# A state-space (Mamba) stage in an audio tower: B·dt·x of five of the 16 states made by GpSimd, their decay put to PSUM by ScalarE, and dt's two halves projected at different states

### What does this kernel compute?

```python
xc = depthwise causal conv of 4 taps over xin, plus conv_b;  xact = silu(xc)
x_dbl = xact @ x_proj_w.T          # 8 columns of dt's rank, 16 of B, 16 of C
dt = softplus(dt_low @ dt_proj_w.T + dt_proj_b);  A = -exp(A_log)
def step(h, t):                    # h: 256 channels x 16 states
    dA  = exp(dt_t[:, :, None] * A[None])
    dBx = (dt_t * x_t)[:, :, None] * B_t[:, None, :]
    h = h * dA + dBx
    y = einsum('bds,bs->bd', h, C_t)
y = (ys + xact * D) * silu(z);  out = y @ out_proj_w.T
```

### What does the change do?

Five of the 16 states, `POOLED` = 2, 4, 7, 10 and 12, are handled in another way:

- GpSimd makes their B·dt·x, into the SBUF buffer `da[h][n % 4]` where the decay used to be. It does so for state n + 2 after its two hc of state n.
- Their decay goes into the PSUM bank `dbx[h]` where the product used to be. ScalarE writes it, and has to wait until the scan before it in that half has read the bank.
- Their row B is spread into `c_all`, not `b_all`, after y_adds(n - 3) in TensorE's order (`pooled_row`), and ScalarE copies it to a new buffer `b_kept` behind the work of state n - 2. `c_all` thus carries 21 rows for a tile, not 16, one after the other.
- For all states ScalarE's copy of C moves from behind the second exponential to between the two.
- dt's two halves, both projected at state 12 before, are projected at 12 and at 13.
- The thresholds of the semaphores follow from that; GpSimd waits at its start for the zero columns.

The scan of such a state reads decay from PSUM and the driving term from SBUF; for the other eleven states it is the other way round, as before.

```diff
--- before.py
+++ after.py
@@ -681,6 +681,7 @@
         da = [[sb(f"da{h}{n}", [H, 2, L + 1]) for n in range(4)] for h in HV]
         state = [sb(f"state{n}", [H, 2, L + 1]) for n in range(4)]
         c_kept = [sb(f"c{n}", [H, W2]) for n in range(2)]
+        b_kept = sb("b_kept", [H, W2])
         hc = [sb(f"hc{n}", [H, W2]) for n in range(8)]
         y = [sb(f"y{h}", [H, W2]) for h in HV]
         psum = lambda n: ctx.enter_context(nc.psum_tensor(f"ma_ps_{n}", [128, 512], F32))
@@ -700,7 +701,7 @@
             "conv", "xact", "z", "gate", "bc_sum", "split", "dtr_sum", "dtr", "dt_sum", "abs", "exp",
             "log", "relu", "dt", "dtx",
 
-            "b", "c", "c_kept", "da", "dbx", "scan", "hc", "y_add", "paired",
+            "b", "c", "c_kept", "made", "da", "dbx", "scan", "hc", "y_add", "paired",
 
             "y_skip", "y", "out", "added")}
         block = ctx.enter_context(nc.Block())
@@ -709,6 +710,27 @@
 
         PAIRED = (5,)
         NPAIR = 2 * len(PAIRED)
+
+        POOLED = (2, 4, 7, 10, 12)
+        NPOOL = 2 * len(POOLED)
+        N_DBX = NS - NPOOL
+        N_SPREAD = DS + len(POOLED)
+
+        def products_of(n):
+
+            return 2 * sum(m not in POOLED for m in range(n))
+
+        def pooled_of(n):
+
+            return 2 * sum(m in POOLED for m in range(n))
+
+        def place_of_c(n):
+
+            return n + sum(m in POOLED for m in range(2, n + 2))
+
+        def place_of_b(n):
+
+            return place_of_c(n - 2) + 1
 
         def run(eng, tile):
 
@@ -770,7 +792,7 @@
                 return {4: lambda: conv_part(t, 0, (0, 1), first), 5: lambda: conv_part(t, 0, (2, 3), first),
                         6: lambda: conv_part(t, 1, (0, 1), first), 7: lambda: conv_part(t, 1, (2, 3), first),
                         8: lambda: (z_half(t, 0), z_half(t, 1)), 9: lambda: bc_rows(t, q),
-                        10: lambda: dt_rank(t, q), 12: lambda: (dt_half(t, 0), dt_half(t, 1))}
+                        10: lambda: dt_rank(t, q), 12: lambda: dt_half(t, 0), 13: lambda: dt_half(t, 1)}
 
             def output(t):
                 pe.wait_ge(s["y"], 2 * (t + 1))
@@ -789,13 +811,20 @@
                 def rows(n):
                     if n == 0:
                         pe.wait_ge(s["split"], 4 * (t + 1))
-                    pe.wait_ge(s["dbx"], done + 2 * n)
-                    pe.matmul(b_all[:, 0:W2], k.select[:, n:n + 1].to_broadcast([128, 128]),
-                              bc[u][:, :], start=True, stop=True).then_inc(s["b"], 1)
-                    pe.wait_ge(s["c_kept"], states + n)
+                    if n not in POOLED:
+                        pe.wait_ge(s["dbx"], t * N_DBX + products_of(n))
+                        pe.matmul(b_all[:, 0:W2], k.select[:, n:n + 1].to_broadcast([128, 128]),
+                                  bc[u][:, :], start=True, stop=True).then_inc(s["b"], 1)
+                    pe.wait_ge(s["c_kept"], t * N_SPREAD + place_of_c(n))
                     pe.matmul(c_all[:, 0:W2],
                               k.select[:, DS + n:DS + n + 1].to_broadcast([128, 128]),
                               bc[u][:, :], start=True, stop=True).then_inc(s["c"], 1)
+
+                def pooled_row(n):
+                    if n in POOLED:
+                        pe.wait_ge(s["c_kept"], t * N_SPREAD + place_of_b(n))
+                        pe.matmul(c_all[:, 0:W2], k.select[:, n:n + 1].to_broadcast([128, 128]),
+                                  bc[u][:, :], start=True, stop=True).then_inc(s["c"], 1)
 
                 def y_adds(n):
                     if n == 0:
@@ -811,6 +840,7 @@
                             .then_inc(s["y_add"], 2 if n - 1 in PAIRED else 1)
 
                 rows(0)
+                pooled_row(2)
                 for n in range(DS):
                     if n + 1 < DS:
                         rows(n + 1)
@@ -820,6 +850,7 @@
                         output(t - 1)
                     if n:
                         y_adds(n - 1)
+                    pooled_row(n + 3)
                 y_adds(DS - 1)
 
             run(pe, tile)
@@ -882,13 +913,22 @@
                 act.wait_ge(s["dt"], 2 * (t + 1))
                 for n in range(DS):
                     for h in HV:
-                        act.wait_ge(s["scan"], done + 2 * n - 7 + h if n >= 4 else done)
-                        act.activation(da[h][n % 4][:, :, 1:L + 1], two(dt[u][h][:, :]), ACT.Exp,
+                        if n in POOLED:
+                            act.wait_ge(s["scan"], done + 2 * n - 1 + h)
+                        else:
+                            act.wait_ge(s["scan"], done + 2 * n - 7 + h if n >= 4 else done)
+                        decay = dbx[h] if n in POOLED else da[h][n % 4]
+                        act.activation(decay[:, :, 1:L + 1], two(dt[u][h][:, :]), ACT.Exp,
                                        scale=a[:, h, n:n + 1]).then_inc(s["da"], 1)
-                    act.wait_ge(s["c"], states + n + 1)
-                    act.wait_ge(s["hc"], done + 2 * (n - 1) if n >= 2 else done)
-                    act.activation(c_kept[n % 2][:, :], c_all[:, 0:W2], ACT.Copy)\
-                        .then_inc(s["c_kept"], 1)
+                        if h == 0:
+                            act.wait_ge(s["c"], t * N_SPREAD + place_of_c(n) + 1)
+                            act.wait_ge(s["hc"], done + 2 * (n - 1) if n >= 2 else done)
+                            act.activation(c_kept[n % 2][:, :], c_all[:, 0:W2], ACT.Copy)\
+                                .then_inc(s["c_kept"], 1)
+                    if n + 2 in POOLED:
+                        act.wait_ge(s["c"], t * N_SPREAD + place_of_b(n + 2) + 1)
+                        act.wait_ge(s["made"], t * NPOOL + pooled_of(n + 2))
+                        act.activation(b_kept[:, :], c_all[:, 0:W2], ACT.Copy).then_inc(s["c_kept"], 1)
                     if n in steps:
                         steps[n]()
 
@@ -896,10 +936,12 @@
 
         @block.gpsimd
         def _(pool):
+            pool.wait_ge(pads, N_PADS)
+
             def tile(t, u, before, more):
-                done, states = t * NS, t * DS
+                done = t * NS
                 for n in range(DS):
-                    pool.wait_ge(s["c_kept"], states + n + 1)
+                    pool.wait_ge(s["c_kept"], t * N_SPREAD + place_of_c(n) + 1)
                     for h in HV:
                         m = 2 * n + h
                         pool.wait_ge(s["scan"], done + m + 1)
@@ -912,6 +954,13 @@
                             pool.wait_ge(s["hc"], done + m + 1)
                             pool.tensor_tensor(hc[m % 8][:, :], hc[m % 8][:, :], hc[(m - 2) % 8][:, :],
                                                ALU.add).then_inc(s["paired"], 1)
+                    if n + 2 in POOLED:
+                        pool.wait_ge(s["c_kept"], t * N_SPREAD + place_of_b(n + 2) + 1)
+                        pool.wait_ge(s["dtx"], 2 * (t + 1))
+                        for h in HV:
+                            pool.wait_ge(s["scan"], done + 2 * (n + 2) - 7 + h if n >= 2 else done)
+                            pool.tensor_tensor(da[h][(n + 2) % 4][:, :, 1:L + 1], two(b_kept[:, :]),
+                                               two(dtx[u][h][:, :]), ALU.mult).then_inc(s["made"], 1)
 
             run(pool, tile)
 
@@ -984,15 +1033,20 @@
                 for n in range(DS):
                     for h in HV:
                         m = 2 * n + h
-                        dve.wait_ge(s["b"], states + n + 1)
-                        dve.wait_ge(s["scan"], done + m - 1 if m >= 2 else done)
-                        dve.tensor_tensor(dbx[h][:, :, 1:L + 1], two(b_all[:, 0:W2]), two(dtx[u][h][:, :]),
-                                          ALU.mult).then_inc(s["dbx"], 1)
-                        dve.wait_ge(s["dbx"], done + m + 1)
+                        if n in POOLED:
+                            dve.wait_ge(s["made"], t * NPOOL + pooled_of(n) + h + 1)
+                            decay, driven = dbx[h], da[h][n % 4][:, :, :]
+                        else:
+                            dve.wait_ge(s["b"], t * N_DBX // 2 + products_of(n) // 2 + 1)
+                            dve.wait_ge(s["scan"], done + m - 1 if m >= 2 else done)
+                            dve.tensor_tensor(dbx[h][:, :, 1:L + 1], two(b_all[:, 0:W2]), two(dtx[u][h][:, :]),
+                                              ALU.mult).then_inc(s["dbx"], 1)
+                            dve.wait_ge(s["dbx"], t * N_DBX + products_of(n) + h + 1)
+                            decay, driven = da[h][n % 4][:, :, :], dbx[h]
                         dve.wait_ge(s["da"], done + m + 1)
                         dve.wait_ge(s["hc"], done + m - 3 if m >= 4 else done)
-                        dve.tensor_tensor_scan(line(state[m % 4][:, :, :]), line(da[h][n % 4][:, :, :]),
-                                               line(dbx[h]), 0.0, ALU.mult, ALU.add).then_inc(s["scan"], 1)
```

(2 more changed lines are left out.)

### What does the profiler show before the change?

The page is one execution under the profiler, slowest core; times in us unless marked ns, Lnnn a source line. Parts: engine busy times, 40 slices in busy tenths (PEclk is TensorE's granted clock), DMA queues, the critical chain, the costliest instruction groups (busy, mean ns, idle before and its releaser), DMA issues. The chain is left out here.

```text
span 3073.7 us, 43978 instructions
## 1 busy us (share of the span) xinstructions
PE 2422.8 (79%) x16426; PEld 1407.0 (46%) x16426; DVE 2118.2 (69%) x4507; ACT 1209.8 (39%) x1941; POOL 654.5 (21%) x632
## 2 busy tenths in 40 slices
PE   6757777777659999977888888777688888876598
PEld 2232222222234444335666666543466666665343
DVE  2347888888946777748888888612788888883332
ACT  4555444545423222243444444234343443441332
POOL 0004555555500000022222222101322222220000
PEclk9878888888879999988888988778798989986699
DMA  1000000000010000002222222210122222220000
GB/s 34 1 9 1 0 0 0 1 0 1 0 42 0 0 1 0 26 11 42 42 39 40 36 39 42 39 25 1 32 42 43 43 42 43 43 41 12 16 1 27
DMA packets 280817, 65.88 MB, mean 21 GB/s; under 512 B 272968, under 2 KB 274464, under 8 KB 280224
## 3 DMA queue, kind: packets, MB, share of 16 engines
q1 hardware_dynamic: 280608, 63.09, 11.0%
HBM read 44.20 MB, written 18.86 MB: 21 GB/s over the span
## 5 line engine op out<-in xcount | busy, mean ns | idle before, releaser
L907 POOL TENSOR_TENSOR ma_hc<-ma_state,ma_c 128x508 f32<-128x508 f32 x256 | 302.1, 1183 | 370.9 <-DVE ma_state L994 186.2
L2079 DVE TENSOR_TENSOR fw_lane_x<-fw_lane_x,fw_lane_p 128x126 f32<-128x126 f32 (+22 forms) x992 | 330.6, 333 | 34.0
L994 DVE TENSOR_TENSOR_SCAN ma_state<-ma_da,ma_ps_dbx 128x510 f32<-128x510 f32 x256 | 311.5, 1217 | 32.6 <-issue 24.1
L2075 DVE TENSOR_TENSOR fw_lane_p<-fw_lane_a,fw_lane_x 128x126 f32<-128x126 f32 (+22 forms) x992 | 273.5, 276 | 29.6
L1658 PE MATMUL fw_p<-fw_w,fw_xs 128*127 128x512 f32 (+1 forms) x512 | 238.2, 600 | 54.0 <-DVE fw_qk L2059 26.3
L809 PE MATMUL ma_ps_y<-ma_hc,const 128*128 128x508 f32 x480 | 257.1, 662 | 8.4 <-POOL ma_hc L907 8.4
L989 DVE TENSOR_TENSOR ma_ps_dbx<-ma_ps_b,ma_dtx 128x508 f32<-128x508 f32 x256 | 172.8, 675 | 39.6 <-PE ma_ps_b L793 39.1
L1094 ACT ACTIVATE ex_sig<-ex_gate,ex_gate_scaled 128x508 f32<-128x508 f32 x128 | 87.5, 683 | 271.2 <-PE ex_gate L1064 271.2
L886 ACT ACTIVATE ma_da<-ma_dt,ma_a 128x508 f32<-128x508 f32 x256 | 168.6, 708 | 39.3 <-DVE ma_dt L946 39.2
L793 PE MATMUL ma_ps_b<-ma_bc,select 128*128 128x508 bf16 x128 | 55.7, 435 | 146.5 <-DVE ma_ps_dbx L989 143.1
L1620 POOL TENSOR_TENSOR fw_qk<-fw_qk,fw_masks 128x512 f32<-128x512 f32 x64 | 82.4, 1289 | 403.2 <-ACT fw_qk L1914 403.2
(11 more groups left out here) (304 smaller groups left out, 4898.4 us busy)
## 6 DMA issues: line engine op xcount, KB each, us to landing
fw_lane_a<-fw_a_dram SPq DMA_DIRECT2D x64, 256.0 KB, 4.1
fw_a_dram<-fw_a_t SPq DMA_DIRECT2D x128, 64.0 KB, 2.1
fw_x_dram<-fw_lane_x SPq DMA_DIRECT2D x64, 128.0 KB, 2.9
fw_x_rows<-fw_x_dram SPq DMA_DIRECT2D x128, 64.0 KB, 3.2
fw_x_t<-fw_x_dram SPq DMA_DIRECT2D x128, 64.0 KB, 2.7
x_in<-in_x SPq DMA_DIRECT2D x4, 512.0 KB
ex_gate_up<-in_gate_up SPq DMA_DIRECT2D x1, 2048.0 KB
out<-h SPq DMA_DIRECT2D x1, 2032.0 KB, 6.2
```

What stands on the lines that cost most here:

```text
L907: pool.tensor_tensor(two(hc[m % 8][:, :]), state[m % 4][:, :, 1:L + 1], two(c_kept[n % 2][:, :]), ALU.mult).then_inc(s["hc"], 1)
L994: dve.tensor_tensor_scan(line(state[m % 4][:, :, :]), line(da[h][n % 4][:, :, :]), line(dbx[h]), 0.0, ALU.mult, ALU.add).then_inc(s["scan" ...
L2075: dve.tensor_tensor(p, lane_a[:, j:j + 1, j + 1:BLOCK].to_broadcast(shape), lane_x[:, 0:shape[1], j:j + 1].to_broadcast(shape), ALU.mult)\
L2079: dve.tensor_tensor(below, below, p, ALU.subtract).then_inc(inverted[j], 1)
```

### How long did it take before?

| quantity | value |
|---|---|
| median of the runs shown | 3078.03 us (3 runs, 3076.59 to 3078.49) |
| profiled execution: its time | 3075.59 us |
| profiled execution: its span, first to last instruction | 3073.7 us |
| mean granted TensorE clock | 0.865 of full speed |
| scans of the stage (L994) | 256, the first at 246.6 us, the last at 853.8 us |

### Faster or slower?

Change in run time: -1.3%.

The changed kernel takes 3037.84 us (median of 4 runs, 3034.83 to 3040.74) against 3077.31 for the kernel before in the same set of runs: ratio 0.9874, 95% interval 0.9862 to 0.9887, so 35 to 42 us less. A second set of runs on another chip gave 0.9893 (0.9877 to 0.9909). Two sets of one kernel may thus differ by some 6 us. The changed kernel did not run on the chip of the first four experiments, so these are set against it by their ratios to the kernel before; the run of the changed kernel once more and the three behind it shared a chip.

What follows compares the result with a forecast made beforehand. VectorE was taken to set the pace. Seven periods 3.47 us shorter (24.3) plus 5.0 in the last tile make 29.3 us: 3075.59 to 3046.3, with 2.44 to the median 3048.7 us; range 3026 to 3066.

Steps and rivals of the forecast that it cites:

- 7.0 us a tile removed: VectorE: ten products a tile, each 0.70 us of its queue, go; 56 us in all if no wait grows.
- The wait at (9,0), 6.1 + 1.3 = 7.4 us: VectorE before state 9's first scan: 6.1 us where it was 3.4, plus 1.3 for z at TensorE's lower clock.
- The walk: One tile followed step by step through the engines, times counted from its first product, 0.05 to 0.1 us for each signal.
- The slow clock: TensorE at 1.2 against 2.4 GHz where it was idle before: 1.3 us added at z, 1.05 at dt.
- State 11, 0.8 + 0.45 us: States 9 to 13: slow records and ScalarE's copy of row B 12 delay exponential (11,0); waits 0.8 + 0.45, before 1.09.
- The wait at (14,0), 3.1 + 1.05 us: Before state 14's first scan: dt's second half behind row B 14, 3.1 us instead of 3.99, plus 1.05 for lower clock.
- the swapped scan: Pooled states' scan on VectorE: 1.22 us taken, bounds 1.13 and 1.22 + 0.48; rival 0.48 slower, 3087 us; slower 0.07.
- The period: Time from one tile to the next: 75.15 us, 3.47 less than 78.62.
- The last tile, 5.0 us: No preparation steps: loses 7.0 of products and 0.5 of wait, pays about 2.5 for late GpSimd products of 10 and 12.
- No wait grows: Rival: row B 10 comes in time and the clock stays up; 56 us less, 3022; chance 0.13 (under 3030).
- waits for GpSimd's products: Rival, GpSimd becomes the pace: multiplies of 1.53 us, 67 us a tile; 3073, no change by measure; chance 0.05.
- advice in "GPSIMD Engine Reference", "Engine selection", against elementwise work on GpSimd: Rival: 1.18 us on GpSimd for 0.675 on VectorE gives + 40 us, 3118, without idle time; 1 in 100.

Runs made afterwards that it cites:

- the first four experiments: Changed kernel with dt's halves together at state 12 (0.9813), no pooled state (1.0019), SiLUs ahead of the copy of B 10 (0.9826), and first and third together (0.9771).
- the three behind it: Changed kernel without state 10 pooled (0.9836); without GpSimd's pairing of states 5 and 6 (0.9901); with SiLUs first, dt's halves together and 14 pooled for 12 (0.9813).
- The version with both edits: Changed kernel with both dt halves at state 12 and ScalarE's table load and SiLUs ahead of the copy of B 10: 3004.51 us, 0.9771; again 3003.76 us, 0.9759.

### Why was the prediction right, point by point?

The forecast was 3048.7 us; 3037.8 was measured, 11 us less, inside the range. Against the profiled execution it was 3046.3, and 3040.7 came. So 5.6 us of the 11 are terms of the sum; the other 5.3 are the step from the profiled execution to the median, taken as 2.4 us up and found 2.9 us down.

- *7.0 us a tile removed.* A pooled state takes VectorE 2.24 us where another takes 3.67: 1.43 for each of five, 7.2. Without pooled states the gain is gone.
- *The wait at (9,0), 6.1 + 1.3 = 7.4 us.* Measured 7.33. The walk had the pairing end at 31.7 us after the tile's first product, and it ends at 31.72; ScalarE's copy of row B 10 ends at 33.75, where the walk had 33.4, and VectorE stands ready 0.4 us later too. The slow clock cost z 1.06 us a tile on average, not 1.3. That ScalarE's copy of this row is the cause is shown from two sides: take the row away (3.94 us), or take the SiLUs from behind it (4.58 us). The pairing in front of it is in the trace but not the cause: without it the time stays.
- *State 11, 0.8 + 0.45 us.* No wait there; 0.48 us at the product of (9,0) instead, which I had not (0.56 with the first tile). I had carried the slow records of the earlier trace rows over to L774, and they ran at 589 ns throughout. TensorE's idle time close before them, 2.91 us in the trace of before, was 1.36 here, and 1.61 now stands in front of z, where I had charged the slow clock too. It was charged at two places and came at one.
- *The wait at (14,0), 3.1 + 1.05 us.* Measured 3.47: the mechanism is right, of the clock's part only 0.4 came. L788 takes 662 ns a record, near full speed. The experiment with both halves at 12 shows the cause, and that losing the wait of 3.5 us is worth 3.5 us a tile (74.26 to 70.74).
- *The split's cast.* Not in my sum: 1.30 us for 0.42, 0.88 a tile. I had put the conflict of VectorE and GpSimd at operations with two inputs in SBUF, and passed over this one-input cast. Its size was misread as well: the 1.16 us of L969 is a mean of two cases, about 0.66 and 1.67 us (lowest, median, highest below, in ns).

```profile
L969 DVE TENSOR_TENSOR ma_y<-ma_y,ma_gate x16: 662/682/1666, 328.5 to 859.4; 128x508 f32<-128x508 f32 x16
```

The seven long ones begin while an hc is under way and end 0.5 us after it, so one meeting costs 1.0 us and not 0.48, and the bound for the swapped scan, 0.48, was too low. The 1.53 us of the hc at 485.87 us is of the same meeting; the multiplies of the change took 1.26.
- *The period.* 75.15 forecast, 74.26 measured. From the parts: -7.2 for products, +2.3 for waits (9.0 to 11.4), +0.9 for the cast make -4.0; measured -4.36, and 0.4 is not accounted for. Part of the nearness is luck: the waits were charged at 7.4 + 1.25 + 4.15 = 12.8 us and came to 11.4, and the cast, 0.9, was not charged at all.
- *The last tile, 5.0 us.* From the scan of (14,0) in the seventh tile to the last scan, 72.7 us became 67.5. The walk's lateness of GpSimd there is in the trace as one wait of 2.31 us for a row of B, not as waits for products: the size is right, the place is not.
- *The rivals.* "No wait grows" falls: the wait at (9,0) grew by 3.9 us, and 11.4 us of waits a tile are more than the 9.0 before. The swapped scan is 18 ns faster. With five pooled states no scan waits for GpSimd's products; with six one does, by 2 us a tile. The Trainium skill's advice in "GPSIMD Engine Reference", "Engine selection", against elementwise work on GpSimd is true of the duration (1.26 against 0.675 us), and the kernel is faster by 35 to 42 us all the same; GpSimd still stood idle for 243.5 us before its hc.

The version with both edits, at a ratio of 0.976 to 0.977, is the fastest that was run, 70 to 74 us under the kernel before; with six pooled states, or without state 10, it is not told apart from it by the whole times.

### What carries over to other kernels?

When work moves to an idle engine, the durations are the easy part; walk the in-order queues and look for what now stands *behind* the new copy or row. Here one copy ahead of a table load took back 3.9 of the 7.2 us a tile that were won, and putting the independent work in front of it took four lines. When a step is split in two to shorten one queue, look where the second half lands on every engine that needs both: here two halves behind a wait each were later than both behind one.

### What was not expected of the hardware?

- A VectorE cast from f32 in SBUF to bf16 in SBUF (64 x 508) took 0.42 us with GpSimd idle and 1.30 us when it began while GpSimd's multiply by C was under way; it ended 0.28 us after that. It took 1299 ns on average in the changed kernel and 422 in all tiles with 14 pooled for 12, where nothing ran beside it. Without state 10 it took 0.42 us in four tiles and 1.16 or 1.17 in the three where the multiply was under way, 740 ns on average. The neighbouring casts from PSUM (0.66 us) never moved. The Trainium skill, "Advanced Engine Details and Errata", "VectorE Performance Modes", says that a copy within SBUF may read through both ports, one of them shared with GpSimd, and that the two then block each other; these rows agree.
- GpSimd's multiply of B and dt·x took 1263 ns where the one of state and C took 1184, at equal size and type. The two differ in their buffers, and whether that is the cause was not tested.
- ScalarE's exponential took 685 ns into PSUM (80 in the changed kernel) and 711 into SBUF (176).
- Behind the same idle time of 1.61 us, z's four records took from 1.97 to 3.67 us in the tiles of the two profiles of the changed kernel, and 1.87 in every tile of the kernels in which TensorE was not idle before them. The clock that TensorE was granted there, and at dt, lengthened two waits of VectorE by 3.7 us in all between these profiles, of the 5.9 us by which the two executions differ; 2.4 us lie outside the stage.
